# Moving two wide masks of a top-k attention from VectorE to GpSimd

## The diff under test

GpSimd makes the masks of tiles 6 and 7, in this order, between its first and its second move; VectorE makes none. GpSimd waits for this section's cutoff and for TensorE's last use of the mask buffer, and signals a semaphore `gated_other` where VectorE signalled `gated_wide`; TensorE waits for it at the same place.

```diff
--- before.py
+++ after.py
@@ -1475,7 +1475,8 @@
         NARROW = 2
         LAST = (2, 6)
         GATES = [0, 1, 2, 3, 5, 4]
-        NG, NV = len(GATES), TB - len(GATES)
+        OTHERS = [6, 7]
+        NG, NV = len(GATES), TB - len(GATES) - len(OTHERS)
         TU = len(CHUNKS)
         NTAL = COUNTS * TB
         PROJ = [(t // 3, t % 3) for t in range(6)] + [(0, 0), (0, 1)]
@@ -1546,7 +1547,7 @@
         placed = r.sem("placed")
         verdict_ready, flag_back, redo = r.sem("verdict_ready"), r.sem("flag_back"), r.sem("redo")
         cutoff_ready, gated = r.sem("cutoff_ready"), r.sem("gated")
-        gated_wide = r.sem("gated_wide")
+        gated_other = r.sem("gated_other")
         t_ready, t_read, pv_done = r.sem("t_ready"), r.sem("t_read"), r.sem("pv_done")
         oT_ready, proj_ready, x_kept, out_done = r.sem("oT_ready"), r.sem("proj_ready"), r.sem("x_kept"), r.sem("out_done")
         think = r.sem("think")
@@ -1645,7 +1646,7 @@
                         pe.wait_ge(gated, n * NG + HALF)
                     if x == NARROW:
                         pe.wait_ge(gated, n * NG + NG)
-                        pe.wait_ge(gated_wide, n * NV + NV)
+                        pe.wait_ge(gated_other, n * len(OTHERS) + len(OTHERS))
                     wait(pe, t_read, n * TU + (x - 1))
                     a = 0
                     for c, lo, hi in CHUNKS[x]:
@@ -1844,6 +1845,11 @@
                         after(did(pool.tensor_tensor(fac[:, :], num[:, :], fac[:, :], ALU.mult)))
                         pool.tensor_tensor(trials[:, p, 2, :], fac[:, :], trials[:, p, 1, :], ALU.add).then_inc(moved, 1)
 
+                    def gate(i):
+
+                        pool.tensor_scalar(short[:, OFF[i]:OFF[i] + (i + 1) * P], columns(h + 2, i), thr[:, p, i:i + 1], STEEP,
+                                           ALU.is_lt, ALU.mult).then_inc(gated_other, 1)
+
                     pool.sem_clear(think)
                     if is_at(n, -1):
                         after(did(pool.memset(k[DH1:P, :, :], 0.0)))
@@ -1862,6 +1868,15 @@
                         place()
                     if counting:
                         first_move()
+                    if gating:
+                        pool.wait_ge(cutoff_ready, n - 1)
+                        wait(pool, t_ready, (n - 2) * TU)
+                        pool.sem_inc(think, 1)
+                        made[0] += 1
+                        after(made[0])
+                        for i in OTHERS:
+                            gate(i)
+                    if counting:
                         second_move()
                     if made[0]:
                         after(made[0])
@@ -2122,12 +2137,6 @@
                         dve.scalar_tensor_tensor(cutoff[:, p, :], thr[:, p, :], STEEP, ceiling[:, :],
                                                  ALU.mult, ALU.min).then_inc(cutoff_ready, 1)
 
-                    def gate(i):
-
-                        wait(dve, t_ready, (n - 2) * TU)
-                        dve.tensor_scalar(short[:, OFF[i]:OFF[i] + (i + 1) * P], columns(hg, i), thr[:, p, i:i + 1], STEEP,
-                                          ALU.is_lt, ALU.mult).then_inc(gated_wide, 1)
-
                     def shares(x):
 
                         lo, hi = ((0, 3), (3, 6), (6, 8))[x]
@@ -2183,8 +2192,6 @@
                         shares(2)
                     if ahead:
                         keep_scores(3)
-                    if gating:
-                        gate(7)
                     if leaving:
                         leave(2)
                     if sorting:
@@ -2193,8 +2200,6 @@
                         keep_scores(4)
                     if sorting:
                         mark(4)
-                    if gating:
-                        gate(6)
                     if ahead:
                         keep_scores(5)
                     if sorting:
```

## The program it belongs to

```python
scores = jnp.einsum('bhqd,bhkd->bhqk', q, k) / np.sqrt(DHEAD)      # 2 x 16 heads, 1024 x 1024
scores = jnp.where(causal_mask[None, None], NEG_INF, scores)
topk_vals, _ = jax.lax.top_k(scores, TOP_K)                        # TOP_K = 64
threshold = topk_vals[..., -1:]
scores = jnp.where(scores < threshold, NEG_INF, scores)
weights = jax.nn.softmax(scores, axis=-1)
out = jnp.einsum('bhqk,bhkd->bhqd', weights, v)
```

## Where the time went without the edit

| | |
|---|---|
| median of 3 runs | 1918.35 us |
| profiled execution: time, span | 1919.13 us, 1917.4 us |
| busy: PE, DVE, ACT, POOL, share of the span | 83%, 78%, 67%, 38% |
| busy from 1300 to 1400 us: PE, DVE, ACT, POOL | 89.28, 94.72, 94.46, 44.55 us |
| granted TensorE clock from 1300 to 1400 us | 1.00 |
| VectorE's masks (L2128), 1024 and 896 columns | 0.75 us, 0.68 us |
| POOL L1802 and L1803, comparisons of 8 columns, mean | 780 ns, 234 ns |

### Profiler output for the unedited kernel

How to read it: one execution, slowest core, us unless ns; L and a number is a source line. 1 busy time by engine, 2 the same in 40 slices (tenths; PEclk the granted TensorE clock), 3 DMA queues, 4 the chain that set the end, 5 groups by cost and what they waited for, 6 DMA issues and landing times. The chain is left out here.

```text
span 1917.4 us, 35031 instructions
## 1 busy us (share of the span) xinstructions
PE 1599.3 (83%) x9488; PEld 950.2 (50%) x9488; DVE 1495.1 (78%) x4758; ACT 1285.7 (67%) x2849; POOL 734.0 (38%) x1659
## 2 busy tenths in 40 slices
PE   4799999899689789976798898898856568888877
PEld 2344555497344356653355555555533345555544
DVE  5688888522646488865899999999978789999964
ACT  4277777564152133336899999999956569999973
POOL 2156654355544100003444444444432323443440
PEclk7699999998689799998899999999987889999978
DMA  6411110122112100012001101101100000110000
GB/s 189 141 30 39 34 29 22 43 94 94 42 72 94 39 1 0 0 23 58 16 19 34 31 20 33 34 17 33 34 17 17 18 17 17 34 33 17 23 23 12
DMA packets 54217, 73.96 MB, mean 39 GB/s; under 512 B 11585, under 2 KB 29763, under 8 KB 54020
## 3 DMA queue, kind: packets, MB, share of 16 engines
q1 hardware_dynamic: 52037, 68.38, 12.2%
q0 software_dynamic: 2048, 4.20, 0.7%
HBM read 38.99 MB, written 25.03 MB: 33 GB/s over the span
## 5 line engine op out<-in xcount | busy, mean ns | idle before, releaser
L1886 ACT ACTIVATE a_trash<-a_sc,a_search 128x1024 bf16<-128x1024 f32 (+7 forms) x768 | 586.1, 767 | 67.6 <-POOL a_search L1822 30.4
L1636 PE MATMUL a_ps_s<-a_k,a_q 128*128 128x512 f32 (+3 forms) x768 | 311.4, 521 | 93.5 <-DVE a_sc L2102 87.2
L1670 PE MATMUL a_ps_o<-a_kT,a_v 128*65 128x512 f32 (+3 forms) x768 | 288.1, 499 | 54.5 <-ACT a_kT L1903 52.7
L1654 PE MATMUL a_ps_t<-g_ident,a_sc 128*128 128x128 f32 x1152 | 228.0, 284 | 19.2 <-ACT a_kT L1903 17.5
L2102 DVE TENSOR_SCALAR_CACHE_REDUCE a_sc<-a_ps_s,g_search 128x1024 f32<-128x1024 f32 (+7 forms) x256 | 207.8, 812 | 25.2 <-PE a_ps_s L1638 17.0
L1636 PEld LDWEIGHTS a_ps_s<-a_k,a_q 128*128 128x128 f32 x768 | 132.0, 196 | 190.2 <-issue 94.0
L751 DVE TENSOR_REDUCE a_top<-a_ps_row 128x1 f32<-128x512 f32 (+3 forms) x384 | 196.1, 553 | 25.8 <-PE a_ps_row L589 20.6
L2062 DVE SCALAR_TENSOR_TENSOR a_below<-a_sc,a_found 128x768 f32<-128x768 f32 (+7 forms) x256 | 211.0, 834 | 1.1
L1656 PE MATMUL a_ps_t<-a_minus,a_short 128*128 128x128 bf16 x1152 | 211.5, 221 | 0.0
L1654 PEld LDWEIGHTS a_ps_t<-g_ident,a_sc 128*128 128x128 f32 x1152 | 164.3, 143 | 89.5 <-ACT a_kT L1903 45.0
L715 ACT ACTIVATE a_prob<-a_ps_col 128x1024 f32<-128x1024 f32 (+7 forms) x256 | 159.3, 650 | 72.6 <-PE a_ps_col L602 69.5
(11 more groups left out here) (302 smaller groups left out, 3298.5 us busy)
## 6 DMA issues: line engine op xcount, KB each, us to landing
a_v<-g_v SPq DMA_DIRECT2D x32, 260.0 KB, 2.4
q1turned<-p_full SPq DMA_DIRECT2D x32, 256.0 KB, 2.0
a_q<-q1turned SPq DMA_DIRECT2D x32, 256.0 KB, 3.6
a_k<-k1turned SPq DMA_DIRECT2D x32, 256.0 KB, 4.0
stack<-p_parts SPq DMA_DIRECT2D x12, 256.0 KB, 3.7
stack<-ls_parts SPq DMA_DIRECT2D x12, 256.0 KB, 4.0
le_q<-stack SPq DMA_DIRECT2D x32, 96.0 KB, 2.2
le_k<-stack SPq DMA_DIRECT2D x32, 96.0 KB, 2.2
```

The source lines that it names most:

```text
L1636: pe.matmul(ps_s[:, j % 2, c:c + w], q[:, p, i * P:width], k[:, p, c:c + w], start=True, stop=True)
L1654: pe.matmul(out, columns(h, i)[:, c * P:(c + 1) * P], g.ident[:, :], is_transpose=True, start=True, stop=False)
L1670: m = pe.matmul(ps_o[0:VW1, lo // HALF, (lo % HALF) * P:CH], v[:, p, c, :], kT[:, u % 2, a * P:b * P], start=(c == 0), stop=(c == LAST[lo ...
L1886: act.activation(trash[:, u % 2, 0:(i + 1) * P], columns(h, i), ACT.Sign, scale=-1.0, bias=trials[:, p, c, i:i + 1], accum_out=balance[:, ...
```

## Forecast, written ahead of the run

The prediction took ScalarE as the pace setter, delayed by GpSimd's late masks through TensorE: 1.7 us in each of about 30 sections, 50 us over the kernel before, giving 1968 us, range 1915 to 2045.

## Measured

New time over old: 1.0266, so slower.

The kernel with the change took 1969.15 us (median, 1965.29 to 1974.25, 8 runs) against 1918.34 us before (1915.82 to 1922.97, 8 runs): a ratio of 1.0266, 95% interval 1.0248 to 1.0284, slower by 50.8 us. The profiled execution has a span of 1973.7 us against 1917.4.

What follows compares the result with a forecast made beforehand.

Steps and rivals of the forecast that it cites:

- That ScalarE sets the pace and VectorE's freed time is worth nothing: In a steady section ScalarE is busy but for three short waits; taking 1.43 us of masks off VectorE saves nothing.
- That two masks do not fit between GpSimd's two moves and that TensorE's third chunk passes this on to ScalarE: GpSimd's 1920 columns overrun its gap of 6.97 us; TensorE's third chunk, 0.75 us of work, waits, delaying ScalarE's exponential.
- The duration of the masks: GpSimd's 1920 columns: 7.3 us at 3.6 ns a column, plus 0.9 us for VectorE's comparisons, ending after 8.2 us.
- The lateness on ScalarE: ScalarE's exponential 2.2 us late, less its 0.48 us wait: 1.7 us in each of about 30 sections, 50 us.
- The second move: GpSimd's second move slips by 1.2 us, hidden behind ScalarE's late exponential; ScalarE's 0.48 us wait for it vanishes.

## Afterwards

### Why the prediction was right on the time and wrong on its parts

The predicted 1968 us and the measured 1969.15 us agree by luck: two errors cancelled. A section's lateness was put at 1.7 us where it was 1.0, and the slower clock of TensorE, worth about 28 us, was left out.

**That ScalarE sets the pace and VectorE's freed time is worth nothing: right but for 4.6 us.** With GpSimd masking only 128 columns of each wide tile and VectorE making no mask, the kernel took 1914.57 us against 1919.12, and the steady section stayed at 28.69 us; VectorE waited 1.58 us for the tally of ScalarE's counts instead of 0.34.

**That two masks do not fit between GpSimd's two moves and that TensorE's third chunk passes this on to ScalarE: right, and this starts the main cause.** The masks ended 7.2 us after the first move, where the gap was 6.97; TensorE was ready after 4.5 and waited 2.75 us. With GpSimd making only one of the masks (3.29 us) the kernel took 1914.69 us: no wait, no loss.

**The duration of the masks: wrong by 1 us.** The prediction let them end 8.2 us after the first move, as 7.3 us of work at 3.6 ns a column and 0.9 us for VectorE's two-input comparisons. The work is 7.08 us, so the rate was good, but the 0.9 us did not occur: VectorE's comparisons of 640 and 1024 columns started while a mask was being made, and neither side was slowed (the comparisons took 0.88 and 1.28 us, as before; the mask of 1024 columns took 3.72 us, and the rate between masks of 128 and of 896 columns, 0.73 and 3.29 us, makes an estimated 3.71). The long durations from which the 0.9 us was guessed belong to small operations that start while a comparison is running, as one of 0.20 us that took 0.77. The Trainium skill ("GPSIMD Engine Reference", section "Performance versus the Vector engine") gives about 2.6 cycles an element for GpSimd's addition of two tensors. At the 1.2 GHz of the page that rate would make an estimated 4.2 us of 1920 columns; the masks are another operation, with one tensor, two arithmetic steps and a bfloat16 result, and took 7.08 us.

**The lateness on ScalarE: too large.** The prediction had ScalarE's exponential 2.2 us late, and 1.7 us of it left after ScalarE's old wait of 0.48 us for the second move was used up; 30 sections made 50 us. Where TensorE's clock held, ScalarE waited 1.29 us, and a section grew by 1.0 us, from 28.7 to 29.7.

**What was missed: TensorE's clock.** The prediction had no term for it. After the 2.75 us of idleness the granted clock fell to about half, 0.50 to 0.69 averaged over the 4.5 us behind the masks, in 21 of 32 sections. Transposes took 0.42 us for 0.28, TensorE fell behind, ScalarE waited a second time (1.10 us), and the section took 31.3 us, or 32.5. With three useless matmuls put into the wait, the masks as late as before, the clock read 1.00 in the steady sections from 960 to 1400 us and the kernel took 1940.86 us instead of 1969.15. So of the 50.8 us about 28 are the clock and about 22 the late masks (net of the 4.6 us that VectorE's freed time brings). That is the main cause of the outcome: TensorE is made to wait for GpSimd's masks, and more than half of the price is the slower clock after the wait. The Trainium skill ("TensorE: Matmul & The Clock Gate", section "What's actually happening") says that the default state is throttled and that activity releases it; the trace agrees, with 0.58 after the idle stretch and 1.00 four microseconds later, and so does the run with the added matmuls.

**The second move: right that it hides, wrong in its size.** The prediction let the second move slip by 1.2 us. In the changed kernel it starts 0.3 us late and, in a section without a fall of the clock, ends 12.38 us after the first move instead of 12.34; ScalarE never waits for it. But with copies of the masks that nobody read, and VectorE's masks kept, it ended after 13.45 us, ScalarE waited 1.59 us for it instead of 0.48, and the kernel took 1949.68 us. My theory behind that run, that GpSimd's time is free as long as TensorE does not wait, was wrong for a kernel that also keeps VectorE's masks. Whether the second move would stay out of the way if the two masks were made in time for TensorE was not tried.

### What to carry to other kernels

An engine's idle gap is bounded by two readers: the next work of its own, and whoever reads the result you put there; here the gap was 6.97 us and the reader came after 4.5. Work moved off an engine that is 95% busy can bring next to nothing if that engine waits for the pace setter, however short the wait: here VectorE waited 0.34 us, and 1.43 us less work a section brought 0.24%. When a change makes TensorE wait, price the stretch after the wait too: look at the granted clock and at the duration of one repeated matmul behind the wait.

### What was not expected of the hardware

- Adding 2.74 us of useless matmuls per section made the kernel 28.3 us faster, because the granted clock stayed at 1.00.
- The same idle time of 2.75 us brought a fall of the clock in 21 of 32 sections and none in the others (0.50 to 0.69, or 1.00, over the next 4.5 us), so sections of one kernel took 29.7, 31.3 or 32.5 us.
- Who started first mattered between VectorE and GpSimd. VectorE's two-input comparisons (0.88 and 1.28 us) that started under GpSimd's long tensor_scalar (3.3 and 3.7 us) left both durations as they were, while a small GpSimd operation (0.20 us) that started under such a comparison took 0.77 us and ended 0.07 us after it.
- VectorE's one-input mask of 896 columns took 1.53 us for 0.68 beside GpSimd's. The Trainium skill ("SBUF — State Buffer", section "Who interferes with whom") says that VectorE's tensor_scalar can enter a two-port mode, and that of such an operation and one of GpSimd whichever issues first keeps the shared ports to its end while the other is fully blocked. If VectorE's mask, a tensor_scalar, ran in such a mode, the trace disagrees: it lost 0.85 us and ended 2.1 us before the GpSimd operation that was running when it started.
